# A depthwise stage whose input planes are laid out a second time, by row residue

### What is the reference?

```python
def reference(x, ...):            # x: (8, 128, 128, 128) f32, B C H W
    p = pad(x, 1)                 # layer 0
    s = concatenate([p shifted down, up, right, left, centre], axis=1)   # 640 channels
    y = conv(s, w1, 1x1) + conv(s, w2, 3x3, dilation 8) + conv(s, w3, 3x3, dilation 12)  # depthwise
    x = conv(y, w4, 1x1, 640 -> 128) + x
    ...                           # layer 1: 1x1, depthwise 3x3, two Mamba-2 scans, batch norm, gate
    return g * x + x
```

### What does the change do?

The host hands the kernel a second copy of `x`, ordered by channel, row residue, row, image and column, so that a partition's row of a channel is 4 KB in one piece; one DMA loads a channel where four did. The two additional blocks of `traw` (2 x 160 values a partition) give way to 2 x 5 values a partition: the 1x1 tap and the centre tap, one for each stack. VectorE adds the two, multiplies the sum with a constant 0/1 mask (loaded once), and adds the product to the centre block: three operations in a row where there were two.

```diff
-        x_c = a["x"].rearrange("b c (m r) w -> c r m b w", r=RES)
...
+        mid_mask = sb("mid_mask", [P, NSTACK, MB])
+        mid_w = sb("mid_w", [P, NSTACK])
+        mid_t = sb("mid_t", [P, NSTACK, MB])
...
-        traw = [wk([P, TN + 2 * TG]) for k in range(2)]
+        traw = [wk([P, TN + 2 * NSTACK]) for k in range(2)]
...
-                for r in range(RES):
-                    sp.dma_start(xa[ch.slot][r * MB:(r + 1) * MB], x_c[ch.c, r]).then_inc(xa_loaded[ch.slot], 16)
+                sp.dma_start(xa[ch.slot].rearrange("p b w -> p (b w)"), a["x_planes"][ch.c]).then_inc(xa_loaded[ch.slot], 16)
...
-                act.wait_ge(xa_loaded[ch.slot], ch.dma(4))
+                act.wait_ge(xa_loaded[ch.slot], ch.dma())
...
-                act.wait_ge(ta_added, ch.count(2))
+                act.wait_ge(ta_added, ch.count(3))
...
-                for e in range(2):
-                    if e:
-                        dve.wait_ge(ta_added, ch.count(2, 1))
-                    dve.tensor_tensor(traw[ch.slot][:, mid:mid + TG], traw[ch.slot][:, mid:mid + TG],
-                                      traw[ch.slot][:, TN + e * TG:TN + (e + 1) * TG], ALU.add).then_inc(ta_added, 1)
-                dve.wait_ge(xa_loaded[ch.slot], ch.dma(4))
+                dve.tensor_tensor(mid_w[:], traw[ch.slot][:, TN:TN + NSTACK], traw[ch.slot][:, TN + NSTACK:TN + 2 * NSTACK], ALU.add).then_inc(ta_added, 1)
+                dve.wait_ge(ta_added, ch.count(3, 1))
+                dve.tensor_tensor(mid_t[:], mid_mask[:], mid_w[:].unsqueeze(2).to_broadcast([P, NSTACK, MB]), ALU.mult).then_inc(ta_added, 1)
+                dve.wait_ge(ta_added, ch.count(3, 2))
+                centre = traw[ch.slot][:, mid:mid + TG].rearrange("p (s m) -> p s m", m=MB)
+                dve.tensor_tensor(centre, centre, mid_t[:], ALU.add).then_inc(ta_added, 1)
+                dve.wait_ge(xa_loaded[ch.slot], ch.dma())
...
+        "x_planes": g["x"].reshape(B, C, MB, RES, W).transpose(1, 3, 2, 0, 4).reshape(C, P, B * W),
```

More of the change, by code:

```diff
@@ L427, in _ @@
         def _(sp):
-            for dst, name in ((w4, "w4T"), (bs3, "bs3"), (b4, "b4"), (lin1, "lin1_w"),
+            for dst, name in ((w4, "w4T"), (bs3, "bs3"), (mid_mask, "mid_mask"), (b4, "b4"), (lin1, "lin1_w"),
                               (lin1b, "lin1_b"), (dww, "dw_w"), (dwb, "dw_b"), (inw, "inw"), (cw, "cw"), (cbB, "cbB"),
@@ L706, in _ @@
         def _(act):
-            act.wait_ge(w_in, 16 * 24)
+            act.wait_ge(w_in, 16 * 25)
             act.activation(nega[:], nega[:], ACT.Exp).then_inc(aprep, 1)
@@ L860, in _ @@
         def _(dve):
-            dve.wait_ge(w_in, 16 * 24)
+            dve.wait_ge(w_in, 16 * 25)
             dve.wait_ge(prep, 19)
@@ L1142, in _ @@
             mm = pe.matmul
-            pe.wait_ge(w_in, 16 * 24)
+            pe.wait_ge(w_in, 16 * 25)
             pe.wait_ge(vprep, 2)
@@ L1425, in toeplitz @@
     import numpy as np
-    t = np.zeros((C, RES, MB, len(COFF) + 2, 5, MB), np.float32)
+    t = np.zeros((C, RES, MB, len(COFF), NSTACK, MB), np.float32)
+    mask = np.zeros((RES, MB, NSTACK, MB), np.float32)
     for r in range(RES):
-        for s in range(5):
+        for s in range(NSTACK):
             sh = -1 if (s, r) == (0, 0) else (1 if (s, r) == (1, 3) else 0)
@@ L1437, in toeplitz @@
                         for k in range(3):
-                            j = COFF.index(dil * (k - 1))
                             if dil == 12 and i == 1 and k == 1:
[L1440 to L1445, removed]
+                                mask[r, mi, s, m] = 1.0
+                            else:
+                                t[:, r, mi, COFF.index(dil * (k - 1)), s, m] = taps[s, :, i, k]
+    own = np.stack([w1, w3[:, :, 1, 1]]).transpose(2, 0, 1).reshape(C, 1, 2 * NSTACK)
+    rows = np.concatenate([t.reshape(C, P, TN), np.broadcast_to(own, (C, P, 2 * NSTACK))], 2)
+    return rows, mask.reshape(P, NSTACK, MB)
 def kernel(**inputs):
@@ L1459 @@
     taps = np.stack([m["mam_conv_w"][0].T, m["mam_conv_w"][1].T[::-1]], 1)
+    bands, mid_mask = toeplitz(c0["conv_w1"].reshape(5, C), c0["conv_w2"].reshape(5, C, 3, 3), c0["conv_w3"].reshape(5, C, 3, 3))
     arrays = {
         "x": g["x"],
+        "x_planes": g["x"].reshape(B, C, MB, RES, W).transpose(1, 3, 2, 0, 4).reshape(C, P, B * W),
         "w4T": c0["conv_w4"].reshape(C, 5, C).transpose(2, 1, 0),
-        "traw": toeplitz(c0["conv_w1"].reshape(5, C), c0["conv_w2"].reshape(5, C, 3, 3), c0["conv_w3"].reshape(5, C, 3, 3)),
+        "traw": bands, "mid_mask": mid_mask,
         "bs3": np.stack([c0["conv_b1"], c0["conv_b2"], c0["conv_b3"]]).reshape(3, 5, C).transpose(2, 0, 1),
```

### What did one profiled run look like?

The page is one execution under the profiler, slowest core; times in us unless marked ns, Lnnn a source line. Parts: engine busy times, 40 slices in busy tenths (PEclk is TensorE's granted clock), DMA queues, the critical chain, the costliest instruction groups (busy, mean ns, idle before and its releaser), DMA issues.

```text
span 8146.9 us, 204026 instructions
## 1 busy us (share of the span) xinstructions
PE 6818.6 (84%) x70276; PEld 4115.6 (51%) x70276; DVE 4703.4 (58%) x9532; ACT 3547.3 (44%) x5265; POOL 2190.7 (27%) x3611
## 2 busy tenths in 40 slices
PE   6777777777678997997997997998899799799766
PEld 2333333333335664664664665665666466466322
DVE  3333333333375775775775776677677577666533
ACT  2333333333234554554554554555455455333355
POOL 0000000000003443443443443443344344244100
PEclk8888888888898998998998998999999899899888
DMA  7888998888863443443443443443444344344699
GB/s 198 225 226 227 228 227 225 226 228 227 226 217 118 147 147 105 148 148 103 148 147 102 149 147 113 142 147 121 132 147 143 109 147 148 116 142 142 238 426 406
DMA packets 854351, 1447.52 MB, mean 178 GB/s; under 512 B 89764, under 2 KB 504068, under 8 KB 811908
## 3 DMA queue, kind: packets, MB, share of 16 engines
q1 hardware_dynamic: 854020, 1443.68, 59.4%
HBM read 885.54 MB, written 557.85 MB: 177 GB/s over the span
## 4 chain that ended last, share of the span: by engine, by line
PE 47%; DVE 9%; issue 7%; DMA 5%; ACT 3%; DVEq 1%; SPq 0%; POOL 0%; ACTq 0%; POOLq 0%
PE bank L1269 6%; PE bank L1276 6%; PE bank L1306 6%; DVE arena L1043 5%; PE bank L1295 3%; DMA result<-arena 3%; PE bank L1328 3%; PE bank L1235 3%; PE bank L1229 2%; PE bank L1246 2%; PE bank L1230 2%; PE bank L1231 2%; PE bank L1233 2%; ACT arena L798 2%; PE bank L1304 2%
## 5 line engine op out<-in xcount | busy, mean ns | idle before, releaser
L1179 PE MATMUL bank<-arena 32*128 32x512 f16 x15360 | 1057.9, 431 | 565.4 <-DVE arena L911 544.1
L964 DVE SCALAR_TENSOR_TENSOR bank<-arena,dww,bank 128x512 f32<-128x512 f32 x1536 | 1058.1, 750 | 134.0 <-ACT bank L764 134.0
L1179 PEld LDWEIGHTS bank<-arena 32*128 32x128 f16 x15360 | 426.3, 103 | 1191.4 <-issue 909.8
L754 ACT ACTIVATE arena<-bank,lin1b 128x512 f32<-128x512 f32 x256 | 176.6, 690 | 1391.2 <-DVE arena L967 1314.3
L682 POOL TENSOR_TENSOR rs<-ssq,minus_half 128x8 f32<-128x8 f32 x256 | 422.2, 1649 | 1240.5 <-DVE ssq L1066 1240.5
L911 DVE TENSOR_SCALAR arena<-bank 128x512 f32<-128x512 f32 x512 | 329.1, 685 | 644.2 <-PE bank L1179 638.8
L674 POOL TENSOR_TENSOR arena<-arena 128x512 f32<-128x512 f32 x256 | 325.9, 1273 | 1216.2 <-DVE arena L1052 1216.2
L731 ACT ACTIVATE arena<-bank 128x512 f32<-128x512 f32 x512 | 275.6, 589 | 828.9 <-PE bank L1179 824.8
L935 DVE SCALAR_TENSOR_TENSOR arena<-bank,cbias,arena 128x512 f32<-128x512 f32 x256 | 192.1, 750 | 728.3 <-PE bank L1236 689.6
L1043 DVE SCALAR_TENSOR_TENSOR arena<-arena,bank 64x64 f32<-64x64 f32 x2048 | 570.6, 279 | 60.2
L1276 PEld LDWEIGHTS bank<-wtok,arena 128*128 128x128 f32 x4096 | 480.4, 193 | 216.6 <-issue 216.6
(11 more groups left out here) (189 smaller groups left out, 13563.4 us busy)
## 6 DMA issues: line engine op xcount, KB each, us to landing
stack_spill<-arena SPq DMA_DIRECT2D x256, 1024.0 KB, 8.7
arena<-stack_spill SPq DMA_DIRECT2D x257, 512.0 KB, 4.1
arena<-s_spill SPq DMA_DIRECT2D x512, 256.0 KB
arena<-stack_spill SPq DMA_DIRECT2D x514, 192.0 KB, 2.6
arena<-y_spill SPq DMA_DIRECT2D x72, 1024.0 KB, 9.7
arena<-in_traw SPq DMA_DIRECT2D x128, 560.0 KB, 5.3
arena<-center_spill SPq DMA_DIRECT2D x257, 256.0 KB, 4.2
arena<-in_x SPq DMA_DIRECT2D x257, 256.0 KB, 4.6
```

The source lines that it names most:

```text
L964: dve.scalar_tensor_tensor(rows(acc_odd) if j == 7 else bank_j, block_source(u, j), dww[:, j:j + 1], bank_j, ALU.mult, ALU.add).then_inc(d ...
L1179: ins = mm(bank[r][:], tw[g, j * TG:j * TG + 4 * MB], xx[g, bs, XB + COFF[j]:XB + COFF[j] + W], start=n == 0, stop=n == len(work) - 1)
```

### How fast was the old version?

| | before |
|---|---|
| median of 3 runs | 8149.92 us (8143.98 to 8153.1) |
| profiled execution, its own time | 8148.63 us |
| its span | 8146.9 us |
| first stage, by the load that follows it (L488) | until 2150 us |
| DMA rate, 300 to 2100 us | 227 GB/s |
| TensorE busy, 300 to 1200 us | 670.68 of 900 us |
| TensorE granted clock, 300 to 1200 us | 0.86 |
| VectorE's adds to the centre block (L896) | 256 x 325 ns |
| VectorE idle before them, ended by the load of `traw` | 765.4 us |

### What happened to the run time?

Faster: a run takes 1.1% less time than it did.

| | before | after |
|---|---|---|
| median | 8151.07 us (8143.98 to 8153.1, 4 runs) | 8063.34 us (8055.8 to 8068.21, 4 runs) |
| ratio | | 0.9893, 95% interval 0.9876 to 0.991 |
| profiled execution, its own time; its span | 8148.63; 8146.9 us | 8059.81; 8058.1 us |
| first stage, by the load that follows it | until 2150.05 us | until 2064.92 us |
| DMA rate, 300 to 2100 us (after: to 2000 us) | 227 GB/s | 227 GB/s |

The kernel became faster by 88 us, a third of the 255 us forecast. All of it lies in the first stage: its end moved by 85.1 us, 0.67 us for each of the 128 channels.

A forecast was written before the change was run, and what follows sets the result against it. The DMA queue was taken to bound the first stage: stores 11.4 us plus cheaper loads make 14.1 us a channel, 14.5 with idle time, for 16.5. Over 128 channels that saves 255 us: 7895 us, range 7800 to 7995.

The forecast's parts named there:

- the 255 us forecast: First stage: 16.5 us a channel falls to 14.5 us, 2.0 us saved on each of 128 channels, 255 us in all.
- The DMA queue sets the pace of the first stage, and TensorE has slack: First stage: queue 89.6% busy, 14.8 of 16.5 us a channel; TensorE needs only 11 to 12 us where not held up.
- A channel's stores cost 11.4 us and its loads get cheaper by 1.7 us: First stage's queue: stores stay at 11.4 us a channel; loads, 4.4 us together before, save 1.7 us.
- the 14.1 us added up for stores and loads: First stage's queue after the change: a channel's stores and loads add up to 14.1 us, before idle time.
- x had been put at 1.2 us and the bands at 0.5 us: First stage's loads, a channel: x falls from 2.7 to 1.5 us, the bands from 1.7 to 1.2 us.
- The rate for x: Loads at the first stage's start: x in 512-byte pieces moves about 195 GB/s; 4 KB pieces put at 341 GB/s.
- Some idle time of the queue stays, so I take 14.5 us for 16.5: First stage: with some queue idle time above the 14.1 us added up, a channel takes 14.5 us instead of 16.5.
- The rival named, the loop from the landed bands over split, eviction and TensorE to the next store: First stage: this loop, not the queue, sets the pace; nothing gained, 8175 us; chance of ending slower 0.02.
- The third operation on VectorE in that loop: First stage, in the rival's case: the third dependent VectorE operation adds at most 0.2 us a channel.
- Later stages don't change: Stages after the first read the old x, so they don't change.

### Why was the prediction wrong?

The main cause: the change can take 1.6 us a channel off the DMA queue, but in this kernel's order of work more than half of that is lost again, because the queue runs dry: it was near empty for 1.1 us a channel, for 0.2 us before, as a channel's stores can't be issued sooner. The time fell by 88 us. With VectorE and ScalarE evicting the first half of a channel ahead of the next channel's split, which keeps the queue from running dry, the same change is worth 205 us (8010.84 to 7805.5 us).

- **The DMA queue sets the pace of the first stage, and TensorE has slack: half right.** The queue was busy 89.6% of the time, and what releases the next store came in only as a rival. There was a second limit: the order of eviction and split, changed alone, made the kernel before 144 us faster. VectorE and ScalarE split channel k+1 before they evict channel k; so the second half of channel k's matmuls waits for the next channel's bands to land, then runs at half the clock after that idle time (6.27 us for 3.43), and the store of channel k is issued 14.2 us after the bands landed (one channel of the kernel after). Average slack of TensorE, a busy share of some 75%, said nothing of that.
- **A channel's stores cost 11.4 us and its loads get cheaper by 1.7 us: the sum was right, its two terms were not.** The whole change saved 1.6 us a channel where the queue was never dry, and a channel then passed in 13.7 us, near the 14.1 us added up for stores and loads. But x had been put at 1.2 us and the bands at 0.5 us. With x laid out anew alone, and the first half evicted ahead of the split, the saving was 1.7 us, and the shorter bands added none. In the old order too, x alone gave the full measured gain (8061.39 us), and the bands alone about 20 us. The rate for x was also misread: of its two slices at 195 GB/s the second held mostly bands (134 of 195 GB/s by the packets' sizes), and the three channels' loads are 3.29 MB, not 3.26.
- **"Some idle time of the queue stays, so I take 14.5 us for 16.5": this step failed.** The queue was busy for 14.1 us a channel (88.9% of 15.9 us), just the time added up, but it stood idle for 1.8 us, not 0.4. The time in which it was near empty rose from 0.2 to 1.1 us a channel, and those 0.9 us are about what the order of work cost: 117 us of the 205, over 128 channels. The forecast added up what the queue has to do and did not set it against the time at which the next store is ready.
- **The rival named, the loop from the landed bands over split, eviction and TensorE to the next store: it named the right loop, with a chance of 0.02 far too small, but not its effect.** It did not make the kernel slower. Queue and loop take turns: at 53 of 107 channels SyncE waited for the last eviction, so a part of the gain passes and a part is lost. The third operation on VectorE in that loop costs 0.17 us; it would account for 21 us at the most.
- **Later stages don't change: right.** The stage's end moved by 85.1 us, the whole time by 88 us.

A simpler account fitted the number as well: 0.159 MB fewer a channel at an unchanged 227 GB/s are 90 us. It was wrong: with x laid out anew and not one byte fewer the time was 8061.39 us.

### What carries over to other kernels?

A queue that is busy 90% of the time may still wait for its next issue. Before a gain on it is counted, follow the chain from the landing of a load to the issue of the next store and set its length against what the queue holds meanwhile; what exceeds it is lost. Here the cure was an order: evict what is done before taking up work that waits for a load. It made the change worth 205 us in place of 88.

### What did the runs show of the hardware?

Full slices that held little but x moved 188 to 245 GB/s with pieces of 512 bytes and 258 to 324 GB/s with pieces of 4 KB, with no stores beside them. Among the stores, with the first half evicted ahead of the split, a packet of 512 bytes took 33 ns, so eight of them 264 ns, and one of 4 KB took 189 ns; the engines were 90.0% and 97.1% busy while the queue was never near empty. The Trainium skill, page "DMA: Bandwidth & Descriptors", section "Specifications", gives 512 B as the least transfer for line rate; in this case the trace disagrees, since pieces of just that size went slower than pieces of 4 KB.

A channel's stores by themselves took 11.4 us for 2.65 MB (2584 KB), 232 GB/s, with engines that the profile shows as 95.6% busy from 2124 to 2136 us, in the last channel but one, while the kernel's last stage moves 424 GB/s. Most of these bytes leave 64 partitions a DMA. The Trainium skill, page "SBUF — State Buffer", section "Door 1: The DMA port swizzle", says that partitions 0 to 63 reach only 8 of 16 ports, with an asymptote of about 218 GB/s; the rate here is near that, but no run stored these bytes from all 128 partitions in one DMA, so the cause is not shown.
